# Two graph layers on one core: maxima over partitions by TensorE, feature scaling in two buffers and shared with ScalarE, a third pair compared early

**Profiler page.** One profiled execution on the slowest core, in us unless ns is written; L12 is line 12 of the kernel. 1 busy time (PEld: TensorE's weight loads), 2 busy tenths in 40 slices (PEclk: granted clock), 3 DMA queues, 4 the chain that ended last, 5 costly groups with the idle time before them and its releaser, 6 DMA issues.

```text
span 740.1 us, 17223 instructions
## 1 busy us (share of the span) xinstructions
PE 656.2 (89%) x6527; PEld 574.8 (78%) x6527; DVE 602.9 (81%) x1312; ACT 573.5 (77%) x789; POOL 134.0 (18%) x194
## 2 busy tenths in 40 slices
PE   0689998999899999953778999999999999999994
PEld 0579997998799999942556888888888888888883
DVE  6767675576566876865999999999999999999993
ACT  3798875777587777744888989797979797989793
POOL 3916013435344542001220000000000000000000
PEclk9999998999999999985999999999999999999997
DMA  8999999999999999111004040404060000000000
GB/s 184 109 108 202 199 155 213 110 214 209 121 103 111 112 105 108 23 33 39 0 2 153 2 153 0 153 0 153 0 208 0 14 0 14 4 11 7 7 13 16
DMA packets 36571, 62.28 MB, mean 84 GB/s; under 512 B 9679, under 2 KB 30081, under 8 KB 35236
## 3 DMA queue, kind: packets, MB, share of 16 engines
q0 software_dynamic: 12800, 25.01, 33.8%
q1 hardware_dynamic: 22678, 36.00, 14.2%
q10 hardware_dynamic: 1038, 0.56, 0.3%
HBM read 121.15 MB, written 15.40 MB: 185 GB/s over the span
## 4 chain that ended last, share of the span: by engine, by line
PE 74%; DVE 7%; DMA 7%; issue 4%; ACT 4%; POOL 1%; SPq 1%; another core or an unknown queue 0%; ACTq 0%; DVEq 0%
PE ps L569 43%; PE ps L507 20%; PE ps L491 10%; DMA arena<-in_adj_dram 6%; DVE arena L1074 4%; PE ps L523 1%; ACT mask L685 1%; ACT arena L763 1%; DMA xs<-in_x_dram 1%; ACT arena L637 1%; SPq L324 1%; POOL arena L405 1%; PE ps L516 1%; DVE arena L1087 1%
## 5 line engine op out<-in xcount | busy, mean ns | idle before, releaser
L569 PE MATMUL ps<-arena 128*128 128x258 f16 x3200 | 362.9, 274 | 26.1 <-DVE arena L1087 10.3
L569 PEld LDWEIGHTS ps<-arena 128*128 128x128 bf16 x3200 | 311.3, 98 | 77.7 <-issue 13.6
L1074 DVE SCALAR_TENSOR_TENSOR arena<-arena,mask 128x500 bf16<-128x500 f32 x400 | 282.8, 750 | 0.0
L685 ACT ACTIVATE mask<-ps 128x1000 fp8e5<-128x1000 f32 x200 | 199.0, 1009 | 55.6 <-PE ps L491 54.1
L753 ACT ACTIVATE arena<-arena 128x1000 bf16<-128x1000 bf16 x200 | 198.6, 1037 | 35.2 <-PE ps L569 18.2
L507 PE MATMUL ps<-arena 128*128 128x257 f16 x1600 | 213.4, 276 | 0.5 <-DVE arena L1025 0.2
L1025 DVE TENSOR_SCALAR arena<-mask 128x1000 fp8e5<-128x1000 uint8 x200 | 139.0, 696 | 89.4 <-ACT mask L685 86.6
L507 PEld LDWEIGHTS ps<-arena 128*128 128x128 fp8e5 x1600 | 149.2, 98 | 19.9 <-DVE arena L1025 1.4
L491 PE MATMUL ps<-arena 128*128 128x125 fp8e5 x1400 | 109.2, 223 | 18.6 <-DMA arena<-in_adj_dram 10.4
L405 POOL DMA_DIRECT2D arena<-in_adj_dram x140 | 95.4, 688 | 126.7 <-PE ps L491 115.8
L491 PEld LDWEIGHTS ps<-arena 128*128 128x128 fp8e5 x1400 | 93.9, 100 | 26.5 <-DMA arena<-in_adj_dram 13.1
(11 more groups left out here) (132 smaller groups left out, 310.1 us busy)
## 6 DMA issues: line engine op xcount, KB each, us to landing
mask_spill<-mask SPq DMA_DIRECT2D x5, 2500.0 KB, 13.8
mask<-mask_spill SPq DMA_DIRECT2D x5, 2500.0 KB, 9.1
arena<-in_adj_dram POOLq DMA_DIRECT2D x35, 327.7 KB, 20.6
arena<-in_adj_dram POOLq DMA_DIRECT2D x35, 219.2 KB, 18.1
arena<-f_row SPq DMA_DIRECT2D x10, 250.0 KB, 6.3
xs<-in_x_dram SPq DMA_DIRECT2D x9, 256.0 KB, 6.0
arena<-in_L_gnn_h_dram SPq DMA_DIRECT2D x9, 256.0 KB
out_dram<-xs SPq DMA_DIRECT2D x10, 224.0 KB
```

The costliest lines, as they stand in the source:

```text
L569: last = nc.tensor.matmul(acc_b[:, t, m, :], src[:, p % 4, j * GW + t * RB:j * GW + t * RB + P], xm[:, k, m].rearrange("p h c -> p (h c)") ...
L685: nc.scalar.activation(mask[:, g % HALF, o * KS:(o + 1) * KS, t * RB:(t + 1) * RB].rearrange("p (b k) c -> p b k c", b=2), banks_of(("octe ...
L1074: last = nc.vector.scalar_tensor_tensor(vbuf[:, p % 4, j * GW:(j + 1) * GW], f1b[:, dsn(q % HALF * GW, GW)], nf2[:, k:k + 1], m, ALU.is_gt ...
```

**Starting point.**

- median of 3 runs: 740.76 us (738.41 to 740.77)
- profiled execution: 741.88 us
- its span, first to last instruction: 740.1 us
- TensorE matmul busy: 656.2 us, 89%
- VectorE busy: 602.9 us, 81%
- ScalarE busy: 573.5 us, 77%
- GpSimd busy: 134.0 us, 18%
- mean granted clock of TensorE: 0.97

**Computes.**

```python
h = relu(layernorm(x))                       # layer 0: mean over neighbours of the same class
a = adj * (y @ y.T)
x = x + 0.9 * (a @ h) / max(a.sum(1), eps) + 0.1 * h0

h = relu(layernorm(x))                       # layer 1: attention over neighbours
Wh = h @ W;  f1 = Wh @ a1;  f2 = Wh @ a2
e = leaky_relu(f1 + f2.T, 0.2)
att = softmax(where(adj > 0, e, -9e15))
x = x + relu(att @ Wh)
```

**Patch.** Five edits:

1. Both `partition_all_reduce` go. VectorE waits for nothing between the two partial maxima; TensorE transposes `pm` (128x2) into PSUM, VectorE reduces the two rows to `gt` and multiplies a 2x2 identity by it (`dg`), TensorE multiplies a 2x128 matrix of ones by `dg`, which puts both maxima on all partitions, and VectorE copies them to `gm`. Both maxima arrive at once.
2. `zs` becomes two buffers, used in turn. Group `c` waits for group `c - 2` to be through (`xm_set >= c - 1`). The second buffer lies where `hsb` and the ones lie, so odd groups wait for `mean_raw` as well.
3. In groups 1, 4 and 7 (`ACT_SCALES`) ScalarE scales by `dwc` too, four more instructions, and GpSimd skips the group.
4. `EARLY_PAIRS` goes from 2 to 3. The third pair's `compare` stands behind `hsb`, its `negative` behind `mw`, its `positive` behind `hi_features(0)`.
5. TensorE's wait for `staged` moves ahead of the new steps.

```diff
-EARLY_PAIRS = 2
+EARLY_PAIRS = 3
+ACT_SCALES = (1, 4, 7)
...
-        zs = stage[:, :].rearrange("p (t m c) -> p t m c", t=T, m=2)
+        zs = [v.rearrange("p (t m c) -> p t m c", t=T, m=2)
+              for v in (stage[:, :], at(19064, T * 2 * F1))]
+        ones2, gt, dg = at(19064, P)[0:2], at(20570, 1)[0:2], at(20572, 2)[0:2]
...
-            for i in range(2):
-                pool.wait_ge(pm_set, i + 1)
-                nc.gpsimd.partition_all_reduce(gm[:, i:i + 1], pm[:, i:i + 1], P, RMAX).then_inc(gm_set, 1)
-
             pool.wait_ge(bw_set, 1)
             for c in range(GROUPS):
-                if c:
-                    pool.wait_ge(xm_set, c)
+                if c in ACT_SCALES:
+                    continue
+                if c % 2:
+                    pool.wait_ge(mean_raw, 1)
+                if c >= 2:
+                    pool.wait_ge(xm_set, c - 1)
                 nc.gpsimd.tensor_tensor(
-                    zs[:, :, 1, :], wh[:, c * T:(c + 1) * T, 0:F1],
+                    zs[c % 2][:, :, 1, :], wh[:, c * T:(c + 1) * T, 0:F1],
                     dwc[:, c * T:(c + 1) * T].unsqueeze(2).to_broadcast([P, T, F1]), ALU.mult
-                    ).then_inc(zx_set, 1)
+                    ).then_inc(zx_pool, 1)
...
+            pe.wait_ge(staged, UNITS)
+            pe.wait_ge(pm_set, 1)
+            nc.tensor.transpose(ps[0:2, 4, 0:P], pm, ident[:]).then_inc(pm_raw, 1)
+            pe.wait_ge(ones2_set, 1)
+            pe.wait_ge(dg_set, 1)
+            nc.tensor.matmul(ps[:, 5, 0:2], ones2, dg, start=True, stop=True).then_inc(gm_raw, 1)
             pe.wait_ge(f1t_set, 2)
-            pe.wait_ge(staged, UNITS)
...
             def hi_features(c):
-                if c:
-                    act.wait_ge(xm_set, c)
-                for t in range(T):
-                    k = c * T + t
-                    last = nc.scalar.activation(zs[:, t, 0, :], wh[:, k, 0:F1], ACT.Copy,
-                                                scale=bwc[:, k:k + 1])
-                last.then_inc(zx_set, 1)
-                act.wait_ge(zx_set, 2 * c + 2)
-                nc.scalar.copy(xm[:, c * T:(c + 1) * T, :, 0, :], zs).then_inc(zx_hi, 1)
+                if c % 2:
+                    act.wait_ge(mean_raw, 1)
+                if c >= 2:
+                    act.wait_ge(xm_set, c - 1)
+                for m, factor in enumerate((bwc, dwc)[0:2 if c in ACT_SCALES else 1]):
+                    for t in range(T):
+                        k = c * T + t
+                        last = nc.scalar.activation(zs[c % 2][:, t, m, :], wh[:, k, 0:F1], ACT.Copy,
+                                                    scale=factor[:, k:k + 1])
+                last.then_inc(zx_act, 1)
+                act.wait_ge(zx_act, c + 1)
+                if c not in ACT_SCALES:
+                    act.wait_ge(zx_pool, c + 1 - sum(a < c for a in ACT_SCALES))
+                nc.scalar.copy(xm[:, c * T:(c + 1) * T, :, 0, :], zs[c % 2]).then_inc(zx_hi, 1)
...
-            for p in range(1, EARLY_PAIRS):
+            for p in range(1, EARLY_PAIRS - 1):
                 positive(0, p, True)
             act.wait_ge(bw_set, 1)
             hi_features(0)
+            positive(0, EARLY_PAIRS - 1, True)
             turn(0, first=True)
...
-            for p in range(EARLY_PAIRS):
+            for p in range(EARLY_PAIRS - 1):
                 compare(0, p, True)
                 negative(0, p, True)
...
-            nc.vector.tensor_reduce(pm[:, 0:1], f2c, AX.X, ALU.max).then_inc(pm_set, 1)
+            nc.vector.tensor_reduce(pm[:, 0:1], f2c, AX.X, ALU.max)
             largest(GROUPS - 1)
+            nc.vector.memset(ones2, 1.0).then_inc(ones2_set, 1)
             dve.wait_ge(top_set, GROUPS)
             nc.vector.tensor_reduce(pm[:, 1:2], top, AX.X, ALU.max).then_inc(pm_set, 1)
-
-            dve.wait_ge(gm_set, 1)
+            dve.wait_ge(pm_raw, 1)
+            chain(nc.vector.tensor_reduce(gt, ps[0:2, 4, 0:P], AX.X, ALU.max))
+            nc.vector.tensor_scalar(dg, ident[0:2, 0:2], gt, None, ALU.mult).then_inc(dg_set, 1)
+            dve.wait_ge(gm_raw, 1)
+            chain(nc.vector.tensor_copy(gm, ps[:, 5, 0:2]))
...
-            dve.wait_ge(gm_set, 2)
             chain(nc.vector.tensor_scalar(sm[:, 2:3], gm[:, 1:2], 1e-30, None, ALU.max))
...
             nc.vector.tensor_scalar(hsb, ident[:], 0.0, hs1, ALU.mult, ALU.add).then_inc(hsb_set, 1)
+            compare(0, EARLY_PAIRS - 1, True)
             dve.wait_ge(mean_raw, 1)
             nc.vector.tensor_scalar(mw, ps[:, 2, 0:F], sm[:, 3:4], None, ALU.mult).then_inc(mw_set, 1)
+            negative(0, EARLY_PAIRS - 1, True)
```

More of the change, by code:

```diff
@@ L262, in graph_layers @@
         hsb_set, mean_raw, mw_set = sem("hsb_set"), sem("mean_raw"), sem("mw_set")
-        pm_set, gm_set, sm_set, bd_set = sem("pm_set"), sem("gm_set"), sem("sm_set"), sem("bd_set")
+        pm_set, sm_set, bd_set = sem("pm_set"), sem("sm_set"), sem("bd_set")
+        ones2_set, pm_raw, dg_set, gm_raw = sem("ones2_set"), sem("pm_raw"), sem("dg_set"), sem("gm_raw")
         row_set, ac_set, bw_set = sem("row_set"), sem("ac_set"), sem("bw_set")
-        zx_set, zx_hi, xm_set = sem("zx_set"), sem("zx_hi"), sem("xm_set")
+        zx_act, zx_pool, zx_hi, xm_set = sem("zx_act"), sem("zx_pool"), sem("zx_hi"), sem("xm_set")
         neg_step = sem("neg_step")
@@ L1142, in low_features @@
                 xg = xm[:, c * T:(c + 1) * T]
-                nc.vector.tensor_tensor(xg[:, :, :, 1, :], zs, xg[:, :, :, 0, :], ALU.subtract
+                nc.vector.tensor_tensor(xg[:, :, :, 1, :], zs[c % 2], xg[:, :, :, 0, :], ALU.subtract
                                         ).then_inc(xm_set, 1)
```

**Predicted.** TensorE bounds the later turns, so time is won only between layers (GpSimd's late scaling) and in turn 0 (VectorE). Entry 3.1 plus groups 2.4 make 5.5 us off the 740.76 us median: 735.3 us, range 733.5 to 737.8.

**After the run.** New time over old: 0.9913, so faster.

| | before | after |
|---|---|---|
| median, 5 runs each | 740.77 us (738.41 to 741.48) | 734.28 us (732.07 to 735.20) |
| ratio, 95% interval | | 0.9913 [0.9889, 0.9937] |
| profiled execution | 741.88 us | 732.07 us |
| its span | 740.1 us | 730.3 us |

6.5 us faster where 5.5 were forecast, 734.3 against 735.3, inside the range.

A forecast was written before the change was run, and what follows sets the result against it.

The forecast's parts named there:

- No all-reduce: Between the layers: GpSimd's configurations go, its first scaling starts once the coefficients are there, minus 5.56 us on this path.
- The chain through TensorE: Between the layers: six dependent steps replace the all-reduces, 1.83 us (bounds 1.3 to 2.5); coefficients come 1.46 us later.
- The entry: Start of turn 0, set by ScalarE: the fourth pair's `negative` at 353.7 against 356.83, 3.1 us won.
- What holds the entry up: Entry into turn 0: two buffers and third early pair limit group 1's cost; without that pair 1.6 us of VectorE's work returns.
- The groups: Turn 0, fourth to eighteenth pair: four collisions of GpSimd's scaling with VectorE's compares instead of seven, 3 x 0.79 = 2.4 us won.
- ScalarE's lead at group 4: Turn 0: ScalarE finishes group 4's features at 361.5, VectorE asks at 362.1, a lead of 0.6 us.
- The rival in which ScalarE becomes the pace: Turn 0: without the lead, groups 4 and 7 cost VectorE 1.3 us each, entry 0.7 more; 738.6 us, chance 0.08.
- TensorE's clock: Rival: TensorE's clock stays at its lower level through turn 0, 12.8 us slower, 753.6 us; chance 0.05.
- Size: Whole change: 3.1 us from the entry plus 2.4 from turn 0's groups, 5.5 us won.

The follow-up runs named there:

- e1: Kernel before with only the maxima moved from GpSimd's all-reduces to TensorE: copy of the columns to turn 1 60.7 us against 64.1; time ratio to before 0.9939.
- e6: The change with one all-reduce put back on GpSimd, its result unread: copy of the columns to turn 1 61.9 us against 58.4; ratio to before 0.9977.
- e4: The change with two early pairs instead of three: copy of the columns to turn 1 57.8 us against 58.4.
- e5: The change with one feature buffer instead of two: copy of the columns to turn 1 61.0 us against 58.4.
- e8: The change with ScalarE scaling groups 3, 5, 7, 9 instead of 1, 4, 7: copy of the columns to turn 1 55.9 us against 58.4.
- e9: The change with ScalarE scaling groups 3, 5, 7, 9 and the third pair's `positive` behind group 1's features: copy of the columns to turn 1 55.8 us; ratio to before 0.9897.
- e7: The change with group 1 scaled by GpSimd again, ScalarE keeping groups 4 and 7: copy of the columns to turn 1 57.3 us against 58.4.

**Why the prediction was right, step by step.**

*No all-reduce: right.* First scaling at 4.9 us behind the copy of the columns, 4.7 by the sum. e1 and e6 show that the idle time comes and goes with the all-reduce alone.

*The chain through TensorE: right, 0.2 us short.* From the second partial maximum's end (333.36) to the negated maxima (335.37) it took 2.01 us against 1.83. The reduction of 2x128, 0.28 by the slope, took 0.28. The handover to TensorE took 0.14 instead of 0.05, the product with the identity 0.22 instead of 0.15, the second round trip 0.73 instead of 0.67. Even so the route won 3.4 us of D (e1), as much as a single all-reduce costs whose result nobody reads (e6). The Trainium skill (GPSIMD Engine Reference, 4.1 Engine selection), which puts reductions over partitions on GPSIMD, is not borne out here.

*The entry: right in sum, 3.3 us won against 3.1.* The fourth pair's `negative` stands 17.5 us behind the copy, 17.7 by the sum; low 1 11.8, 12.0 by it. One detail was off: GpSimd's first scaling does not meet the third compare, it ends at 338.01 as that begins. It meets `hsb` instead, which takes 0.92 us where it took 0.29, so that two errors of the sum, some 0.8 and 0.6 us, nearly cancel ahead of VectorE's wait.

*What holds the entry up: wrong in one sentence.* The prediction credited the third early pair with 1.6 us. e4 shows it to cost 0.6. The sum moved the compare into time in which VectorE waits, and that was right; but without the move it stands in the same wait, a few instructions on, and the moved `positive` lies on ScalarE's path, which the sum had itself named as the one that sets the entry. The forecast was not hurt, since it stepped through the changed kernel as it is; only the undoing was priced wrongly. The same sentence credits the two buffers, and there it holds: without the second one the entry is 0.9 us longer (e5).

*The groups: right.* Seven groups in 34.0 us, 2.4 less, three of them at 4.4. ScalarE's lead at group 4 was 0.6 us, as summed (its rounding ends at 357.48, the low half starts at 358.08), and VectorE has no wait there or at group 7. The rival in which ScalarE becomes the pace did not come about; e8 and e9 show that even four double groups are carried as long as they alternate, but for 0.14 us at group 9.

*TensorE's clock.* The lower level did come back in turn 0, in two of the twelve profiles: the first one after and that of e5. The prediction had held against it that TensorE's gaps only get shorter. One got longer, that ahead of the fourth pair, here before and after:

```profile
357.39 1.94 PE L569 MATMUL ps<-arena 128*128 128x258 f16 x16 [0.83 <-DVE arena L1087]
```
```profile
350.18 8.92 PE L578 MATMUL ps<-arena 128*128 128x258 f16 x64 [2.04 <-DVE arena L1102]
```

In the first profile after (windows: length, busy us and instructions of PE, PEld, DVE, ACT, POOL, then the granted clock, the DMA share and GB/s):

```profile
347.30:350.90 3.60, 1.56 (x15) 1.16 (x13) 3.60 (x6) 3.31 (x7) 0.00 (x0) 1.00 0.00 0
350.90:354.30 3.40, 3.40 (x18) 2.39 (x17) 3.40 (x6) 3.23 (x5) 0.06 (x1) 0.50 0.00 0
354.30:358.00 3.70, 3.70 (x35) 3.25 (x34) 3.70 (x6) 3.67 (x10) 1.04 (x1) 1.00 0.01 2
```

TensorE finished its first three pairs at 348.1, waited 2.0 us for the fourth, and ran at the lower level for 3.4 us: 0.19 us a matmul instead of 0.11. In e5 the wait was 2.35 us, and the clock 0.70 and 0.64 in the two windows from 356.0 to 361.2. In the change it cost nothing: D is the same to 0.01 us in its second profile, which shows 1.00 from 350.0 to 360.0. VectorE never waits for TensorE here, and TensorE has caught up by 359.8, where its gaps return. In no profile did the lower level last through turn 0, as the rival had it.

*Size.* 5.7 us by D against 5.5. The medians say 6.5, with an interval of 4.7 to 8.2.

**What to carry to other kernels.**

A `partition_all_reduce` of 0.4 us was paid for by the next ordinary GpSimd instruction, which came some 7 us later: look for MODIFY_POOL_CONFIG in the trace, and see whether the idle time behind it has cover. Put what is moved early into a wait only after asking whether it would have stood in that wait anyway, and whether one of its companions on another engine lies on the path. A wait can cover a collision of two engines; when the wait is taken away, price the collision.

**What the hardware showed that I had not expected.**

Beside a GpSimd tensor_tensor the larger VectorE instructions with their tensors in SBUF were stretched if they began while it ran, all four kinds that met one: two compares from 1.38 to 2.17 us (only the one that begins beside it, 0.73 to 1.52), the f32 product for `hsb` from 0.29 to 0.92, `negative` in bf16 from 0.41 to 1.00, the low half from 1.22 to 2.11. An instruction that had begun some 0.2 us earlier kept its time, and then GpSimd's scaling was the longer one. It takes 1.05 us alone; in the kernel before it takes 1.48 where it begins 0.16 us behind a compare, and 1.16 where it begins 0.15 us behind a `negative` (362.18 in the earlier trace rows):

```profile
348.04 2.18 DVE L1074 SCALAR_TENSOR_TENSOR arena<-arena,mask 128x500 bf16<-128x500 f32 x2
348.20 1.48 POOL L437 TENSOR_TENSOR stage<-arena 128x516 f32<-128x516 f32 x1 [2.44 <-DVE arena L1143]
...
362.03 0.41 DVE L1087 TENSOR_SCALAR arena<-arena 128x1000 bf16<-128x1000 bf16 x1
```

The scaled mean, whose tensor comes from PSUM, was not stretched: 0.34 us beside GpSimd (341.39 in e7), 0.35 alone. The Trainium skill (GPSIMD Engine Reference, 8. Key points) names VectorE instructions in a 2-port mode or with two SBUF inputs. The compares and the low half have two inputs in SBUF and agree with that; in which mode the `hsb` product and `negative` ran, no row shows.
